# Graph network kernel: the setup's node counts by matmul, edge arrays loaded as 112 and 15 rows, bucket counts shared by two engines, later waits for table stores

### What is the reference?

```python
src, dst = src[argsort(dst)], sort(dst)          # 200000 edges and 12500 self loops
edge_index = jnp.stack([src, dst])
h = relu(layernorm(x)); x = x + L0(h, edge_index)         # GAT, 4 heads, then GAT, 1 head, log_softmax
h = relu(layernorm(x)); x = x + L1(h, edge_index, edge_attr_16)   # edge MLP, summed by src, node MLP
h = relu(layernorm(x)); x = x + L2(h, edge_index)         # two GCN convolutions with batch norm
h = relu(layernorm(x)); x = x + L3(h, src, dst)           # mean over neighbours, two projections
```

### Which lines change?

- SyncE's loads: dst and src each as 112 rows, 15 rows and the short row; dst and its two columns first, then src; `dst_d` is stored when the five loads of dst are there, before x is loaded. The stores of the small tables come after the x load; the three loads and stores that read them back or follow the transposes (`piece_idx`, `ebi`, `loc_d`) move into block 1. `eb_f_d` and `ebB` are gone. The memset of F comes after those that SyncE waits for. The cast of src waits for src alone and stands further down.
- Counts of tile heads: each head is split into node tile and place in it (7 low bits). Two one-hot tensors of the 1664 heads are multiplied on TensorE (13 matmuls, summed in PSUM) to a table of 128 places by 98 tiles; a running sum over tiles and two more matmuls give for every node the heads below it. All 98 columns of indices are there before the first gather.
- POOL issues its 98 gathers in straight-line code, held back only by the two halves of the buffer (now at another place of `wk`).
- VectorE takes buckets 76 to 111 (36 sweeps, `is_lt` in place of `Sign`, brought to ACT's scale by one operation at the end), two or three ahead of each group's wait; ACT keeps 76.
- The three large stores wait for groups 1, 3 and 5 of VectorE's compares and signal `late_zero`, which SyncE waits for in a block of its own ahead of the first `attention`. `empty` and `bounds` have changed places between `hs`, `F` and `wk`.

```diff
-        ebB, junk = hslot(5), hslot(6)
         same = hslot(6)
         dstT = fslot(5).bitcast(I32)
-        empty = hs[:, 7 * ROW:7 * ROW + FILL * RW]
-        bounds = wk[:, 4 * GW:4 * GW + NB]
+        empty = F[:, 7 * ROW:7 * ROW + FILL * RW]
+        bounds = hs[:, 7 * ROW:7 * ROW + NB]
...
-                for buf, ap in ((dstI, dstf), (srcI, srcf)):
-                    sp.dma_start(buf[0:127, :], ap[0:127 * ROW].rearrange("(p j) -> p j", p=127)).then_inc(loads.sem, 16)
-                    sp.dma_start(buf[127:128, 0:LAST], flat(ap[127 * ROW:E])).then_inc(loads.sem, 16)
+
+                def in_rows(buf, ap, done):
+
+                    for p0, p1 in ((0, 112), (112, 127)):
+                        sp.dma_start(buf[p0:p1, :], ap[p0 * ROW:p1 * ROW].rearrange("(p j) -> p j", j=ROW)).then_inc(done.sem, 16)
+                    sp.dma_start(buf[127:128, 0:LAST], flat(ap[127 * ROW:E])).then_inc(done.sem, 16)
+
+                in_rows(dstI, dstf, loads)
 
                 sp.dma_start(prevI[1:P, :], dstf[0:127 * ROW].rearrange("(p j) -> p j", j=ROW)[:, ROW - 1:ROW]).then_inc(loads.sem, 16)
 
                 sp.dma_start(idx[0:P - 1, 1:2], dstf[LAST:E].rearrange("(p j) -> p j", j=ROW)[:, ROW - LAST:ROW - LAST + 1]).then_inc(loads.sem, 16)
+                in_rows(srcI, srcf, loads2)
+                sp.wait_ge(loads.sem, loads.after(16 * 5))
+                sp.dma_start(dst_d.rearrange("(p g) c -> p (g c)", p=P), dstI).then_inc(loads.sem, 16)
                 sp.dma_start(xs[:, 0:(NT - 1) * D].rearrange("p (i f) -> p i f", f=D),
                              t["x"][0:(NT - 1) * P, :].rearrange("(i p) f -> p i f", p=P)).then_inc(x_in.sem, 16)
                 sp.dma_start(xs[0:N - (NT - 1) * P, (NT - 1) * D:NT * D], t["x"][(NT - 1) * P:N, :]).then_inc(x_in.sem, 16)
                 sp.wait_ge(loads.sem, loads.after(16 * 6))
-                sp.dma_start(dst_d.rearrange("(p g) c -> p (g c)", p=P), dstI).then_inc(loads.sem, 16)
-                sp.wait_ge(loads.sem, loads.after(16 * 7))
                 sp.wait_ge(dve_c.sem, dve_c.after(2))
+                sp.dma_start(eb_i_d, st6[0:G, 4 * P:5 * P].bitcast(I32)).then_inc(stores.sem, 16)
+                sp.dma_start(keep_d.rearrange("(p n) -> p n", p=P), same_ends[:, :]).then_inc(tables_zero.sem, 16)
+                sp.dma_start(piece_d.rearrange("(p n) -> p n", p=P), piece_i).then_inc(stores.sem, 16)
                 sp.dma_start(same_d, same).then_inc(tables_zero.sem, 16)
-                sp.dma_start(keep_d.rearrange("(p n) -> p n", p=P), same_ends[:, :]).then_inc(loads2.sem, 16)
-                sp.dma_start(piece_d.rearrange("(p n) -> p n", p=P), piece_i).then_inc(loads2.sem, 16)
-                sp.dma_start(eb_i_d, st6[0:G, 4 * P:5 * P].bitcast(I32)).then_inc(loads2.sem, 16)
-                sp.dma_start(eb_f_d, st6[0:G, 3 * P:4 * P]).then_inc(loads2.sem, 16)
-                sp.wait_ge(loads2.sem, loads2.after(64))
-                sp.dma_start(piece_idx[:, :].unsqueeze(2), piece_d.rearrange("(m c x) -> c m x", c=P, x=1)).then_inc(loads2.sem, 16)
-                sp.dma_start(ebi[0:1, :], eb_i_d.rearrange("(a g) p -> a (g p)", a=1)).then_inc(loads2.sem, 16)
-                sp.dma_start(ebB, eb_f_d.rearrange("(a g) p -> a (g p)", a=1).broadcast_to([P, K])).then_inc(loads2.sem, 16)
-                sp.wait_ge(dve_b.sem, dve_b.after(4 + G))
-                sp.dma_start(loc_d, loc_plain).then_inc(loads2.sem, 16)
-                sp.wait_ge(loads2.sem, loads2.after(128))
...
-                v.memset(F[:, 0:4 * ROW], 0.0).then_inc(dve_a.sem, 1)
                 v.memset(dstI[96:128, LAST:], N).then_inc(dve_b.sem, 1)
                 v.memset(srcI[96:128, LAST:], N).then_inc(dve_b.sem, 1)
                 v.memset(idx[:, 0:2], -1).then_inc(dve_b.sem, 1)
                 v.memset(xs[:, (NT - 1) * D:], 0.0).then_inc(dve_b.sem, 1)
+                v.memset(F[:, 0:4 * ROW], 0.0).then_inc(dve_a.sem, 1)
...
-                v.wait_ge(loads.sem, loads.after(16 * 6))
-                v.tensor_copy(srcF, srcI)
+                v.wait_ge(loads.sem, loads.after(16 * 5))
                 v.tensor_copy(st6[:, 2 * P:2 * P + 2], idx[:, 0:2])
                 link(v.tensor_copy(dstF, dstI))
...
+                v.wait_ge(loads2.sem, loads2.after(16 * 3))
+                v.tensor_copy(srcF, srcI)
...
-                v.tensor_copy(st6[0:G, 4 * P:5 * P].bitcast(I32), PS[0:G, 0:P])
-                link(v.tensor_copy(st6[0:G, 3 * P:4 * P], PS[0:G, 0:P]))
+                link(v.tensor_copy(st6[0:G, 4 * P:5 * P].bitcast(I32), PS[0:G, 0:P]))
...
+        lo_hot = fslot(4).rearrange("p (g c) -> p g c", c=P)
+        hi_hot = hslot(5)[:, 0:G * NT].rearrange("p (g c) -> p g c", c=NT)
+        junk, few = hslot(0), hslot(1)[:, 0:P]
+        ON_ACT = 76
...
-                with v.Fori(0, NG // 2) as i:
-                    for b in range(2):
-                        q = i * 2 + b
-
-                        for j in range(GRP):
-                            c = q * GRP + j
-                            v.tensor_scalar(junk, ebB, nodeid[:, bass.ds(c, 1)], 0.0, ALU.is_lt, ALU.add,
-                                            accum_out=cnt[:, bass.ds(c, 1)]).then_inc(dve_a.sem, 1)
-                            v.wait_ge(dve_a.sem, dve_a.after(q * (GRP + 1) + j + 1))
-
-                        of_group = cnt[:, bass.ds(q * GRP, GRP)]
-                        v.tensor_scalar(of_group, of_group, -1.0, 0.0, ALU.add, ALU.max).then_inc(dve_a.sem, 1)
-                        v.wait_ge(dve_a.sem, dve_a.after((q + 1) * (GRP + 1)))
-
-                        v.wait_ge(half_in[b].sem, half_in[b].after(i * (16 * GRP)))
-                        v.tensor_scalar(idx[:, b * HALF:b * HALF + GRP], of_group, 0.0, None, ALU.add).then_inc(idx_ready.sem, 1)
-                    for b in range(2):
-                        q = i * 2 + b
-
-                        v.wait_ge(half_in[b].sem, half_in[b].after((i + 1) * (16 * GRP)))
-                        for j in range(GRP):
-                            c = q * GRP + j
-                            v.tensor_scalar(junk[:, 0:P], rows[:, (b * GRP + j) * P:(b * GRP + j + 1) * P],
-                                            nodeid[:, bass.ds(c, 1)], 0.0, ALU.is_lt, ALU.add,
-                                            accum_out=cnt2[:, bass.ds(c, 1)]).then_inc(dve_b.sem, 1)
-                            v.wait_ge(dve_b.sem, dve_b.after(c + 1))
+                v.memset(ones, 1.0)
+                v.tensor_scalar(before_m, iota_row[:, :], pcol[:, 0:1], None, ALU.is_gt)
+                link(v.tensor_copy(first_i.bitcast(I32), first_f))
+                link(v.tensor_scalar(lo_i.bitcast(I32), first_i.bitcast(I32), P - 1, None, ALU.bitwise_and))
+                link(v.tensor_copy(lo_f, lo_i.bitcast(I32)))
+                link(v.tensor_tensor(hi_f, first_f, lo_f, ALU.subtract))
+                link(v.tensor_scalar(hi_f, hi_f, 1.0 / P, None, ALU.mult))
+                v.tensor_tensor(lo_hot, iota_row[:, :].unsqueeze(1).broadcast_to([P, G, P]),
+                                lo_f.unsqueeze(2).broadcast_to([P, G, P]), ALU.is_equal).then_inc(dve_a.sem, 1)
+                v.tensor_tensor(hi_hot, iota_row[:, 0:NT].unsqueeze(1).broadcast_to([P, G, NT]),
+                                hi_f.unsqueeze(2).broadcast_to([P, G, NT]), ALU.is_equal).then_inc(dve_a.sem, 1)
+                v.wait_ge(pe_b.sem, pe_b.after(1))
+                link(v.tensor_copy(tally_h[:, 0:NT], PS[:, 0:NT]))
+                link(v.tensor_tensor_scan(tally_x[:, 0:NT], ones[:, 0:NT], tally_h[:, 0:NT], 0.0, ALU.mult, ALU.add))
+                link(v.tensor_tensor(tally_x[:, 0:NT], tally_x[:, 0:NT], tally_h[:, 0:NT], ALU.subtract))
+                v.nop().then_inc(dve_a.sem, 1)
+                v.wait_ge(pe_b.sem, pe_b.after(2))
+                link(v.tensor_scalar(cnt, PS[:, 512:512 + NT], -1.0, 0.0, ALU.add, ALU.max))
+                v.tensor_copy(tile_idx, cnt).then_inc(idx_ready.sem, 1)
+
+                own = list(range(ON_ACT, NB))
+                for q in range(NG):
+                    for b in own[q * len(own) // NG:(q + 1) * len(own) // NG]:
+                        link(v.tensor_scalar(junk, srcF, bounds[:, b:b + 1], 0.0, ALU.is_lt, ALU.add, accum_out=below[:, 1 + b:2 + b]))
+                    v.wait_ge(half_in[q % 2].sem, half_in[q % 2].after((q // 2 + 1) * (16 * GRP)))
+                    for c in range(q * GRP, (q + 1) * GRP):
+                        link(v.tensor_scalar(few, rows[:, c % (2 * GRP) * P:(c % (2 * GRP) + 1) * P], nodeid[:, c:c + 1], 0.0,
+                                             ALU.is_lt, ALU.add, accum_out=cnt2[:, c:c + 1]))
+                    v.nop().then_inc(dve_b.sem, 1)
+                v.tensor_scalar(below[:, 1 + ON_ACT:], below[:, 1 + ON_ACT:], 2.0, -float(ROW), ALU.mult, ALU.add)
...
-                for b in range(NB):
+                for b in range(ON_ACT):
...
+                pe.wait_ge(dve_a.sem, dve_a.after(2))
+                for g in range(G):
```

(28 more changed lines are left out.)

27 lines of the change are left out of this document (11 added, 16 removed).

### What did one profiled run look like?

One profiled execution on the slowest core, in us unless ns is written; L12 is line 12 of the kernel. 1 busy time (PEld: TensorE's weight loads), 2 busy tenths in 40 slices (PEclk: granted clock), 3 DMA queues, 4 the chain that ended last, 5 costly groups with the idle time before them and its releaser, 6 DMA issues. The chain is left out here.

```text
span 20502.2 us, 165236 instructions
## 1 busy us (share of the span) xinstructions
PE 7525.1 (37%) x38450; PEld 6323.7 (31%) x38450; DVE 7503.3 (37%) x22143; ACT 1625.2 (8%) x3907; POOL 11531.6 (56%) x12130
## 2 busy tenths in 40 slices
PE   0322223222223333335555556433333333523334
PEld 0222223122222111125555555333333333323333
DVE  6244443344444333343333333322232222332223
ACT  4000000000000000022222222000000000010000
POOL 1566664566664666634444443566656666456665
PEclk6555555555555555558888888555555555555555
DMA  2322221311111111012222223211111111111111
GB/s 103 59 52 51 52 52 48 45 44 44 44 44 32 11 11 11 11 43 69 68 68 68 68 68 64 63 46 46 46 52 46 46 46 46 29 51 46 46 46 50
DMA packets 1320804, 994.38 MB, mean 49 GB/s; under 512 B 748811, under 2 KB 1144948, under 8 KB 1318394
## 3 DMA queue, kind: packets, MB, share of 16 engines
q0 software_dynamic: 387456, 692.11, 14.2%
q1 hardware_dynamic: 932306, 291.92, 6.5%
q10 hardware_dynamic: 584, 5.21, 0.1%
HBM read 869.35 MB, written 132.39 MB: 49 GB/s over the span
## 5 line engine op out<-in xcount | busy, mean ns | idle before, releaser
L744 POOL DMA_INDIRECT wk<-tab,srcT x4992 | 4721.2, 946 | 2760.7 <-issue 1461.2
L757 PE MATMUL PS<-wk 128*128 128x128 f32 x9984 | 2588.9, 441 | 4666.3 <-DMA wk<-tab,srcT 4634.4
L904 POOL DMA_INDIRECT hs<-tab_g,srcT x3328 | 3147.8, 946 | 1946.7 <-issue 952.4
L757 PEld LDWEIGHTS PS<-wk 128*128 128x128 f32 x9984 | 2221.8, 327 | 5033.2 <-DMA wk<-tab,srcT 4998.1
L780 DVE TENSOR_TENSOR F<-F,PS 128x128 f32 x4992 | 1440.7, 289 | 5022.0 <-PE PS L757 2163.0
L1638 POOL DMA_INDIRECT hs<-tab,hs x1776 | 1682.1, 947 | 1947.1 <-DMA hs<-rec_d 1387.2
L1487 POOL DMA_INDIRECT rec_d<-hs x1664 | 1620.1, 974 | 1000.4 <-DVE hs L1459 500.6
L996 DVE TENSOR_TENSOR F<-F,PS 128x126 f32 x3328 | 951.8, 286 | 2631.4 <-ACT hs L893 1227.5
L952 PE MATMUL PS<-wk,hs 128*128 128x128 f32 x6656 | 1269.2, 368 | 782.4 <-issue 393.6
L952 PEld LDWEIGHTS PS<-wk,hs 128*128 128x128 f32 x6656 | 1181.6, 275 | 872.3 <-issue 809.4
L1453 DVE SCALAR_TENSOR_TENSOR hs<-iota_row,hs,PS 128x112 f32<-128x112 f32 x1664 | 473.8, 329 | 1235.7 <-remote 966.5
(11 more groups left out here) (328 smaller groups left out, 10924.3 us busy)
## 6 DMA issues: line engine op xcount, KB each, us to landing
hs<-tab_b SPq DMA_DIRECT2D x1776, 56.0 KB
wk<-tab,srcT POOLq DMA_INDIRECT x4992
hs<-tab_g,srcT POOLq DMA_INDIRECT x3328
hs<-tab,hs POOLq DMA_INDIRECT x1776
rec_d<-hs POOLq DMA_INDIRECT x1664
tab<-wk SPq DMA_DIRECT2D x42, 448.0 KB
rec_d<-hs SPq DMA_DIRECT2D x1, 15984.0 KB
hs<-rec_d SPq DMA_DIRECT2D x444, 36.0 KB
```

The costliest lines, as they stand in the source:

```text
L744: pool.indirect_dma_start(gbuf[k % (2 * HALF)], None, table, bass.IndirectOffsetOnAxis(srcT[:, k:k + 1], 0))\
L757: last = pe.matmul(tile_of(bank(g % NBK), u), gbuf[j], onehot[j], start=True, stop=True)
L904: pool.indirect_dma_start(gt[n % 2][:, j, :], None, table, bass.IndirectOffsetOnAxis(srcT[:, n * BT + j:n * BT + j + 1], 0))\
```

### How fast was the old version?

| | us |
|---|---|
| median of three runs | 20519.65 |
| lowest and highest | 20519.04, 20531.65 |
| the profiled execution | 20504.3 |
| its span | 20502.2 |
| busy PE, DVE, ACT, POOL | 7525.1, 7503.3, 1625.2, 11531.6 |

### Did it help?

Faster: a run takes 1.2% less time than it did.

The kernel after takes 20255.4 us (median of four runs, 20248.4 to 20289.8); the kernel before, run beside it, 20519.4 (20512.6 to 20531.7). The ratio is 0.9875, with a 95% interval of 0.9862 to 0.9887. The forecast was 20258. The profiled execution of after takes 20256.9 us, its span 20255.1, against 20504.3 and 20502.2 before: 247 us less, and 264 less by the medians.

What follows compares the result with a forecast made beforehand. VectorE with its waits was taken to bound block 1 before, POOL's gathers after. Block 0's −78, block 1's −185.4 and +1.4 gave −262, so 20519.65 became 20258 us; range 20240 to 20300.

Steps and rivals of the forecast that it cites:

- Block 0: Setup's first block: VectorE's 66.1 us load wait goes, block 1 begins at 44.4 instead of 122.35, −78 us.
- The step that had no row: Block 0's loads: 112 rows spread over 16 DMA engines, 15 rows over 15, so dst lands at about 12.
- The prelude: Block 1's node-count work before the first gather: 12 us, bounds 8 to 20.
- The new bound: Block 1: POOL's 98 gathers in a row, 14 groups of 7, take 122.5 us.
- rival (a): Block 1: VectorE at the loop's prices becomes the bound, stores hold gathers near the upper bound; 20290, chance 0.17.
- The store waits: Two `whole_rows` stores and `rec_d` inside block 1's gathers cost POOL 7 us, bounds 0 and 33.
- The upper bound of 33 us: Most the stores could cost block 1's gathers: twice 19.6 less the 6 of sweeps beside, plus 7.
- the length of block 1: Prelude 12, gathers 122.5, tail 6.4, stores 7: 147.9 us against 333.3 before, −185.4.
- VectorE's sum of 110: Block 1: VectorE's 36 sweeps at 2.0 and 98 compares at 0.39, 72 + 38, under POOL's 122.5.
- the sum's + 1.4: Term added to −78 and −185.4 to give −262; the extra block's barrier before attention was put at 1 us.
- Rival (b): Block 0: loads don't spread, dst at 42, src at 75, 55 us later; 20313, chance 0.05.
- Rival (c): From 9200 to 11200 us TensorE's clock falls to 0.5, matmuls take 757 us more; 21015, chance 0.02.

Runs made afterwards that it cites:

- the stage: Kernel after plus a block behind block 1: 600 linked compares, then 840 linked at every seventh, each beside 196 gathers; timed 21034.8, 21039.7 and 21065.0 us.
- the better version: Kernel after with unlinked compares, 88 counts on ScalarE instead of 76, VectorE's 24 sweeps ahead of groups 0 to 10; 20085.9 us, ratio 0.9864.

### Why was the prediction right, and where it was not?

**Block 0** came out as worked out: VectorE without a wait at 14.4, SyncE free of x at 36.7 (34 predicted), the four small stores off by 38.7 (37), block 1's first instruction at 44.08 (44.4). The step that had no row, how a load of 112 rows spreads, is shown by undoing it.

**The prelude** was put at 12 us between bounds of 8 and 20: 56.17 − 44.08 = 12.1.

**The new bound** is GpSimd, as said, with 98 gathers 1.25 apart. The compares stand 0.39 apart and the sweeps 1.99, so straight-line code was the right price and rival (a)'s wrong; when its mechanism was made by hand it cost 5 us, net of the late starts that went with it.

**The store waits** were put at 4 + 1 + 2 = 7 us; they are 3.30 + 1.65 + 2.29 and 0.2, 7.4, and they go when the stores are moved. The Trainium skill ("DMA: Bandwidth & Descriptors", section "Queues, rings and completion order") has each DMA engine take turns between queues by whole packets. That speaks against this placing, and the holes agree with it; it gives no size. It didn't turn the balance, since the stores behind the gathers cost 58 us in SyncE's queue. The upper bound of 33 us doesn't come out of its own terms: twice 19.6 less 6, plus 7, is 40, or 34 if the 6 comes off each. The measured 7.4 lies far below either.

**The step that failed** is the length of block 1: "12 + 122.5 + 6.4 + 7 = 147.9". It is 205.0 − 44.1 = 160.9, 13.0 more. The sum has no term for the late starts: 5.0 us of GpSimd's pace ahead of group 10, and a tail behind the last gather of 14.3 us instead of 6.4, since the second set of them falls in groups 11 and 12. VectorE's sum of 110 under GpSimd's 122.5 gave it 12 us of slack, and I took that for enough. The other missed term is the 2.8 us in the bn_stats.

**The total** hit partly by luck. For the profiled execution the sum gave 20242; it took 20256.9, 14.6 more: these two terms are 15.8, and the sum's + 1.4, of which 1 stands for the added block and 0.4 for nothing that it names, didn't show. The median then met 20258 because I carried the saving to the median of before, 15.35 above its profiled execution, while the profiled execution of after stands at its own median. The saving by the trace is 247, not 262. The range, 20240 to 20300, held both.

**Rival (b)**, the loads not spreading, has the right mechanism by the undone split and a price of 55 where 65 was measured. **Rival (c)** didn't come: from 9200 to 11200 us the granted clock is 0.83 and TensorE busy 1155.6 us, as in the earlier trace rows.

### What carries over to other kernels?

Look at how many partitions a load has before you ask for bandwidth: 127 rows went through one engine at 24 GB/s; with 112 + 15 rows the loads of the same stretch together moved 205, and 65 us of setup hung on it. When work is taken off one engine, work out the next bound from the trace, and don't count slack on VectorE beside a long row of GpSimd gathers as safe: the delay there is one for each instruction, so leave few and long ones, and none ahead of the last groups. A total that comes out right proves little when a run's spread is as large as the missed term; compare the stretches.

### What did the runs show of the hardware that I had not expected?

**VectorE starts late beside gathers.** With both at full pace the first late start comes 15 us after the first gather (12 gathers). From then on VectorE starts an instruction each 1.40 us on average, with or without a semaphore on it. In block 1, where VectorE is less dense, late starts come 21 to 32 us after the last pause of the gathers: 156.1 to 176.7 and 116.0 to 148.4 in the kernel after, 97.2 to 120.4 and 127.0 to 149.7 with the stores moved. That is no rule: with all counts on ScalarE they were back at 158.7, 5 us after a pause of 1.8. For linked compares the delays are near multiples of 0.35 us, up to 2.45; where compares aren't linked, single waits of 9.7 us in the stage and 7.4 us in block 1 were seen. They end when GpSimd pauses in block 1, but in the stages only 26 to 28 us after its last gather. GpSimd and ScalarE are not slowed (gathers 1.25 apart, counts 1.67). What is held, and why it lasts beyond the gathers, stays open: no other engine and no DMA queue shows anything in that time. The Trainium skill ("SBUF — State Buffer", section "Who interferes with whom") says that a VectorE instruction with one SBUF input outside its two-port modes, such as a tensor_scalar that also writes out its accumulator, does not contend with GpSimd for SBUF ports. That is the instruction used here, and it started late 99 times beside 196 gathers. The two needn't clash: a compare still took 0.35 us, and eleven started while GpSimd did nothing, most of them over 1 us late, so these delays don't look like a shared port. Whether copies or tensor_tensor are hit in the same way wasn't tried.

**A loop's pace depends on code that stands far from it.** The fourteen rounds of seven bn_stats are unchanged, but VectorE's gap between rounds is 0.43 us in the kernel after and in the variants whose block 1 keeps 36 sweeps in straight-line code, and 0.22 before, with the loop put back, with no sweeps, and in the better version. It is 0.22 too with the same block 1 and one of the added blocks of compares behind it, so block 1's code as such doesn't make it slow. Over 14 rounds that is the 2.8 us; a row of after's timeline:

```profile
222.30 1.67 DVE L499 BATCH_NORM_STATS2 st<-xs  x7 [0.43 <-issue]
```

64 more nops left it at 0.43, and so did the unlinked compares; the better version, with 12 sweeps fewer on top of these, has 0.22. The cause was not looked for.

**A small load can hold SyncE's queue.** The `ebi` load of 6.5 KB kept it for 14.62 us beside ScalarE's large stores, and for 2.14 in the kernel before. It hid here, since nothing in block 1 waits for SyncE before its group 1.
